# One comparison per visit instead of a product of two one-hots, in the counts stage of a graph kernel

### What does this kernel compute?

```python
msgs = feature[edge_src]                       # layer 0
neigh = jax.ops.segment_sum(msgs, edge_dst, num_segments=N_NODES)
h = jax.nn.relu((feature + neigh) @ W1 + b1)
...
agg = jax.ops.segment_sum(x[src], dst, num_segments=n)   # layer 2
deg = jax.ops.segment_sum(jnp.ones((src.shape[0],)), dst, num_segments=n)
mean_neigh = agg / jnp.maximum(deg, 1.0)[:, None]
```

### What does the change do?

The moving one-hot of a visit is made by one tensor-scalar operation: the column numbers 0 to 195 are compared with one key per partition and multiplied by one weight per partition. Key (`hi` times 4 plus the row modulo 4) and weight (2^-12, 1 or 0) are worked out once for all visits, before the stage; in the stage, those of 16 visits are copied to 32-bit floats, and 16 operations follow, one per visit. The tiles `ba_row`, `ba_hi` and `ba_packed` go, the moving tile is laid out visit by visit without interleaving, and TensorE waits for 8 visits at a time instead of 16.

```diff
@@ -468,6 +468,14 @@
             chain(ve.tensor_tensor(r, rows[:, j0:j1, :], nodeid[:, j0:j1].unsqueeze(2).to_broadcast([P, j1 - j0, P]), ALU.is_lt))
             chain(ve.tensor_reduce(some[:, j0:j1], r, AX.X, ALU.add))
         m = chain(ve.scalar_tensor_tensor(out=c.rp[:, 0:NB], in0=full[:], scalar=float(P), in1=some[:], op0=ALU.mult, op1=ALU.add))
+        upper, valid = (k2[:].rearrange("p i e -> p (i e)").bitcast(F16)[:, n * NVISV:(n + 1) * NVISV] for n in range(2))
+        chain(ve.tensor_scalar(c.row, c.row, -1.0, float(VR), ALU.max, ALU.min))
+        chain(ve.tensor_scalar(upper, c.row, float(CW), None, ALU.is_ge), ve.tensor_scalar(valid, c.row, 0.0, None, ALU.is_ge),
+              ve.scalar_tensor_tensor(out=c.hi, in0=c.hi, scalar=float(CW), in1=c.row, op0=ALU.mult, op1=ALU.add))
+        chain(ve.scalar_tensor_tensor(out=c.hi, in0=upper, scalar=-float(CW), in1=c.hi, op0=ALU.mult, op1=ALU.add),
+              ve.scalar_tensor_tensor(out=c.row, in0=c.row, scalar=VR - 1.0, in1=valid, op0=ALU.is_le, op1=ALU.mult))
+        chain(ve.tensor_scalar(upper, upper, 1.0 - LOW, LOW, ALU.mult, ALU.add))
+        chain(ve.tensor_tensor(c.row, c.row, upper, ALU.mult))
         edges.moves(0, EBATCH - 1 - ER)
         edges.last_moves()
         edges.batches(20, EBATCH - 1 - ER)
@@ -851,14 +859,12 @@
 
     def __init__(self, nc, c, ctx):
         self.nc, self.c = nc, c
-        self.row_hot = ctx.enter_context(nc.sbuf_tensor("ba_row", [P, 2, UV, VR, 2], BF16))
-        self.hi_hot = ctx.enter_context(nc.sbuf_tensor("ba_hi", [P, 2, UV, NB, 2], BF16))
-        self.packed = ctx.enter_context(nc.sbuf_tensor("ba_packed", [P, 2, UV, CW, 2], BF16))
-        self.mov = ctx.enter_context(nc.sbuf_tensor("ba_mov", [P, HOTS // 2, NB, CW, 2], BF16))
+        self.keys = ctx.enter_context(nc.sbuf_tensor("ba_keys", [P, 2, 2, UNIT], F32))
+        self.mov = ctx.enter_context(nc.sbuf_tensor("ba_mov", [P, HOTS, CCOL], BF16))
         self.sta = ctx.enter_context(nc.sbuf_tensor("ba_sta", [P, HOTS // 2, P, 2], BF16))
         self.stage = ctx.enter_context(nc.sbuf_tensor("ba_stage", [P, 2, NB * HALF], F32))
         self.ps = ctx.enter_context(nc.psum_tensor("ba_ps", [P, BANKS * 512], F32))
-        self.s_row, self.s_parts, self.s_hot, self.s_vis, self.s_evict, self.s_clear = (c.sem("ba_" + n) for n in ("row", "parts", "hot", "vis", "evict", "clear"))
+        self.s_keys, self.s_hot, self.s_vis, self.s_evict, self.s_clear = (c.sem("ba_" + n) for n in ("keys", "hot", "vis", "evict", "clear"))
         self.s_store = [c.sem(f"ba_store{k}") for k in range(2)]
 
     def start(self):
@@ -886,16 +892,14 @@
 
         ve, c = self.nc.vector, self.c
         u, visits = slice(par * UV, (par + 1) * UV), bass.DynSlice(t, UNIT)
-        row, hi, packed = self.row_hot[:, par, :, :, :], self.hi_hot[:, par, :, :, :], self.packed[:, par, :, :, :]
+        keys = self.keys[:, par, :, :]
         ve.wait_ge(self.s_hot, t + 1)
-        pairs_of_one_hots(ve, row, c.iota2, c.row[:, visits], VR, UV).then_inc(self.s_row, UNIT)
-        pairs_of_one_hots(ve, hi, c.iota2, c.hi[:, visits], NB, UV).then_inc(self.s_parts, UNIT)
-        ve.wait_ge(self.s_row, t + UNIT)
-        ve.scalar_tensor_tensor(out=packed, in0=row[:, :, 0:CW, :], scalar=LOW, in1=row[:, :, CW:VR, :], op0=ALU.mult, op1=ALU.add).then_inc(self.s_parts, UNIT)
+        ve.tensor_copy(keys, c.key[:, :, visits]).then_inc(self.s_keys, UNIT)
         ve.wait_ge(self.s_vis, t + UNIT)
         pairs_of_one_hots(ve, self.sta[:, u, :, :], c.iota2, c.lo[:, visits], P, UV)
-        ve.wait_ge(self.s_parts, t * 2 + 2 * UNIT)
-        ve.tensor_tensor(self.mov[:, u, :, :, :], hi.unsqueeze(3).to_broadcast([P, UV, NB, CW, 2]), packed.unsqueeze(2).to_broadcast([P, UV, NB, CW, 2]), ALU.mult).then_inc(self.s_hot, UNIT)
+        ve.wait_ge(self.s_keys, t + UNIT)
+        for k in range(UNIT):
+            ve.tensor_scalar(self.mov[:, par * UNIT + k, :], c.iota[:, 0:CCOL], keys[:, 0, k:k + 1], keys[:, 1, k:k + 1], ALU.is_equal, ALU.mult).then_inc(self.s_hot, 1)
 
     def registers(self, unit):
 
@@ -910,12 +914,12 @@
 
         pe = self.nc.tensor
         regs = self.registers(unit)
-        pe.wait_ge(self.s_hot, t + 2 * UNIT + 1)
         for k in range(UNIT):
             if k % UV == 0:
+                pe.wait_ge(self.s_hot, t + UNIT + 1 + k + UV)
                 pe.wait_ge(self.s_clear, needed[(par * UNIT + k) // UV] & TABLE)
             u = par * UV + k // 2
-            pe.matmul(self.ps[:, bass.DynSlice(regs[k], CCOL)], self.sta[:, u, :, k % 2], self.mov[:, u, :, :, k % 2].rearrange("p h d -> p (h d)"), start=False, stop=True, skip_group_check=True).then_inc(self.s_vis, 1)
+            pe.matmul(self.ps[:, bass.DynSlice(regs[k], CCOL)], self.sta[:, u, :, k % 2], self.mov[:, par * UNIT + k, :], start=False, stop=True, skip_group_check=True).then_inc(self.s_vis, 1)
 
     def quad_ends(self, b):
 
@@ -2929,7 +2933,8 @@
         c.first = ctx.enter_context(ExitStack())
         place_first_weights(c, lambda n, shape: c.first.enter_context(nc.sbuf_tensor(n, shape, F32)))
         with ExitStack() as k:
-            c.hi, c.row, c.lo = (k.enter_context(nc.sbuf_tensor(n, [P, NVISV], F16)) for n in ("hi", "row", "lo"))
+            c.lo, c.key = (k.enter_context(nc.sbuf_tensor(n, shape, F16)) for n, shape in (("lo", [P, NVISV]), ("key", [P, 2, NVISV])))
+            c.hi, c.row = c.key[:, 0, :], c.key[:, 1, :]
             with ExitStack() as e:
                 edges = EdgeTerms(nc, c, a, e)
                 index = index_loads(nc, c, a["src"], a["dst"], a["edge_weight"], lambda n, shape, dt: e.enter_context(nc.sbuf_tensor(n, shape, dt)))
```

### Where does the old version spend its time?

How to read it: one execution, slowest core, us unless ns; L and a number is a source line. 1 busy time by engine, 2 the same in 40 slices (tenths; PEclk the granted TensorE clock), 3 DMA queues, 4 the chain that set the end, 5 groups by cost and what they waited for, 6 DMA issues and landing times. The chain is left out here.

```text
span 6204.2 us, 94157 instructions
## 1 busy us (share of the span) xinstructions
PE 4180.3 (67%) x26748; PEld 2890.9 (47%) x26749; DVE 3563.2 (57%) x4995; ACT 1538.6 (25%) x2987; POOL 2664.3 (43%) x2304
## 2 busy tenths in 40 slices
PE   4666544569946666666666666666666643799999
PEld 2334433459923333333333333333333332798888
DVE  3305789888765565565655555655655555995000
ACT  2343344621200011122222222333333333111000
POOL 3320375069654544544444445444444413783000
PEclk8678675679967777788777778877777765899999
DMA  5455552446432222333333334333443442567887
GB/s 156 138 159 137 171 214 115 171 177 231 166 113 59 82 79 86 103 102 103 104 105 114 114 113 125 122 119 121 132 127 121 128 158 85 187 230 253 300 300 264
DMA packets 594217, 912.44 MB, mean 147 GB/s; under 512 B 107139, under 2 KB 519186, under 8 KB 574861
## 3 DMA queue, kind: packets, MB, share of 16 engines
q1 hardware_dynamic: 412752, 521.23, 25.2%
q10 hardware_dynamic: 117359, 250.68, 11.1%
q0 software_dynamic: 63984, 139.16, 8.7%
HBM read 608.73 MB, written 311.95 MB: 148 GB/s over the span
## 5 line engine op out<-in xcount | busy, mean ns | idle before, releaser
L1806 POOL DMA_INDIRECT at_qg<-q_d,at_slot x1616 | 1577.5, 976 | 1770.4 <-DVE at_S L2191 1238.9
L1016 PE MATMUL bw_ps<-bw_mov,bw_sta 128*128 128x392 bf16 x7056 | 1812.6, 376 | 572.8 <-issue 472.4
L1016 PEld LDWEIGHTS bw_ps<-bw_mov,bw_sta 128*128 128x128 bf16 x7056 | 668.5, 106 | 1115.7 <-issue 912.1
L2110 PE MATMUL at_psk<-at_kp,at_hot 128*128 x4848 | 673.1, 244 | 605.5 <-issue 365.3
L2110 PEld LDWEIGHTS at_psk<-at_kp,at_hot 128*128 128x128 bf16 x4848 | 461.1, 105 | 1008.9 <-issue 836.5
L2185 DVE TENSOR_TENSOR at_qg<-at_qg,at_psk 128x816 f32<-128x816 f32 (+1 forms) x303 | 275.0, 908 | 1057.8 <-remote 896.2
L843 DVE TENSOR_TENSOR bw_mov<-bw_ps,lo 128x3136 bf16<-128x3136 f16 x294 | 524.6, 1784 | 223.5 <-remote 104.1
L1038 ACT COPY xall<-bw_ps 128x392 f32<-128x392 f32 x520 | 251.8, 484 | 1563.2 <-PE bw_ps L1016 722.0
L918 PE MATMUL ba_ps<-ba_mov,ba_sta 128*128 128x196 bf16 x2368 | 383.0, 331 | 345.8 <-issue 143.4
L999 DVE TENSOR_TENSOR bw_sta<-bw_raw,kw 128x1024 bf16<-128x1024 bf16 x882 | 555.5, 686 | 0.0
L1596 PE MATMUL at_p3t<-tile,room 128*128 128x256 f32 (+1 forms) x2450 | 525.1, 376 | 4.6 <-ACT room L1179 4.6
(11 more groups left out here) (555 smaller groups left out, 5251.9 us busy)
## 6 DMA issues: line engine op xcount, KB each, us to landing
tile<-adw_d SPq DMA_DIRECT2D x23, 6272.0 KB, 18.7
adw_d<-xall ACTq DMA_DIRECT2D x65, 1568.0 KB
adj_d<-ba_stage ACTq DMA_DIRECT2D x50, 1568.0 KB, 5.2
l0raw<-adj_d SPq DMA_DIRECT2D x50, 1568.0 KB, 6.5
tile<-adj_d SPq DMA_DIRECT2D x50, 1568.0 KB, 6.5
adw_d<-bw_stage ACTq DMA_DIRECT2D x33, 1568.0 KB
at_rel<-rel_d SPq DMA_DIRECT2D x101, 512.0 KB
et_attr<-in_edge_attr SPq DMA_DIRECT2D x48, 1024.0 KB
```

Of the source, the lines that this page charges most:

```text
L1016: ins = pe.matmul(self.ps[:, bass.DynSlice(place, WCOL)], self.sta[:, k, u // 2, :, u % 2], self.mov[:, u // 2, :, u % 2], start=False, st ...
L1806: pool.indirect_dma_start(out=self.rows[:, ring, b, :], out_offset=None, in_=self.q_d[:, :], in_offset=bass.IndirectOffsetOnAxis(ap=self.s ...
L2110: ins = pe.matmul(ps_k[:, at:at + KW], hot[:, par, sum(ROUNDS[:r]) + u, :], kp[:].rearrange("p j k n -> p (j k n)")[:, bass.DynSlice(place ...
```

### What were the times without the change?

| | us |
|---|---|
| time, median of 3 runs (lowest, highest) | 6190.32 (6187.79, 6194.56) |
| profiled execution's time, its span | 6205.96, 6204.2 |
| busy over the span: TensorE, VectorE, GpSimd, ScalarE | 4180.3, 3563.2, 2664.3, 1538.6 |
| counts stage: first and last matmul start | 539.6, 1254.8 |
| counts stage: VectorE idle before the stationary one-hots, of it until TensorE | 112.0, 101.1 |
| counts stage: TensorE idle before its matmuls until the product, until a slot is cleared | 133.7, 68.7 |
| counts stage: ScalarE idle before evictions until TensorE | 399.3 |
| last wait of VectorE before the stage, for TensorE | 152.8 |

### What was predicted before the run?

The prediction took VectorE to pace the counts stage and summed +6 us (VectorE's work), -10 us (earlier TensorE start) and +27 us (GpSimd contention) to +23 us, 6213 us, 8 times in 10 between 6150 and 6275 us.

### What happened to the run time?

New time over old: 1.0257, so slower.

The kernel after takes 6357.19 us (median of 9 runs, 6291.38 to 6374.76), against 6188.73 us before (10 runs, 6176.48 to 6203.97): ratio 1.0257, 95% interval 1.0226 to 1.0289. It is slower by about 2.6%, and lies above the predicted range. Its runs spread more than those of before.

What follows compares the result with a forecast made beforehand.

Steps and rivals of the forecast that it cites:

- Who paces the stage: Counts stage: VectorE sets the pace, 3.59 us per undisturbed unit of 16 visits, and gains or losses pass to the end.
- The cost of a comparison: Counts stage, VectorE: 0.10 to 0.16 us per comparison of 196 elements, 1.6 to 2.6 us for 16, likeliest 2.4.
- VectorE gains nothing: +6 us: Counts stage: 2.46 us a unit removed, 2.5 us added with the copy; +0.04 us x 148 = +6 us.
- The overlap of 0.08 us between neighbours: VectorE: neighbouring operations overlap by 0.08 us, as a product of 1.79 us is followed after 1.71 us.
- the 0.18 to 0.24 us before it: VectorE: length of one comparison of 196 elements before subtracting the overlap, about 0.18 to 0.24 us.
- The slope of 0.30 ns an element: VectorE: pace per element from two 2-byte tensor-scalar rows, (733 - 619) / 384 = 0.30 ns.
- a gain or loss of VectorE in full, times 148: Counts stage: VectorE's change per unit, +0.04 us, counted whole over 148 units, passed to the end by a barrier.
- Contention with GpSimd: Counts stage, 908 to 1025 us, where GpSimd multiplies: 18 operations a unit instead of 5 lose time, about +27 us.
- The count of units: Stretch where GpSimd multiplies: VectorE gets through 7 or 8 fewer units, at 3.6 us each.
- The earlier start of TensorE: Counts stage: TensorE may start after 8 visits instead of 16, put at -10 us.
- The preparation of keys and weights: Before the counts stage: new work on the tables falls into VectorE's idle 152.8 us and is free.
- The other side: Counts stage: a comparison costs only 0.12 us, saving 52 us, kernel about 6150 us; faster by over 0.2% given 0.29.

### Why was the prediction wrong?

**Main cause.** The kernel is slower because each of the 2368 small comparisons costs VectorE 0.241 us from start to start, of which only 0.05 us is its 196 columns and 0.19 us is fixed. Sixteen of them take 3.86 us where the four operations they replace take 2.46 us, and a unit of 16 visits goes from 3.59 to 5.08 us on the engine that sets the pace. When the per-partition weight alone was replaced by a constant, which makes each comparison 0.180 us and a unit 4.10 us, the kernel took 6232.17 us, a ratio of 1.0055 to before instead of 1.0257.

**Who paces the stage: right.** The prediction took VectorE as the pacing engine and let the result go through to the end. TensorE's waits for the moving one-hots rose from 133.7 to 394.1 us, and the last matmul of the stage starts 153.4 us later, of 163.6 us in the whole span. TensorE's matmuls became longer too, 356 ns in the mean instead of 331, at a granted clock of 0.54 instead of 0.71 between 545 and 660 us (means between its two levels, 0.5 for 1.2 GHz and 1 for 2.4 GHz). But there it waited for VectorE between its groups, so its own pace did not set that of the unit.

**The cost of a comparison: this step failed.** It was put at 0.10 to 0.16 us, likeliest 2.4 us for 16, so that "VectorE gains nothing: +6 us". It measured 0.241 us and 3.86 us for 16; with the copy 3.95 instead of 2.5. That is a surplus over before of 1.49 us a unit, 220 us over 148 units, against the 6 us of the sum. The overlap of 0.08 us between neighbours was right (16 comparisons of 0.31 us at the shortest follow each other after 0.241); the 0.18 to 0.24 us before it was not. Two things went wrong in it. The slope of 0.30 ns an element came from two long rows of different kinds, one with a per-partition operand (733 ns for 2048 elements) and one with constants only (619 ns for 1664); the runs give 0.26 ns. With that slope the row with one operand alone gives 733 - 0.26 x 1852 = 251 ns for 196 elements, close to what a comparison with one per-partition operand measured (251 ns at the shortest, 262 in the median). The larger part is the second per-partition operand, for which no row of before was read: 0.180 us with one, 0.240 us with two, and the second arithmetic operation itself is free (comparison alone and comparison times a constant both 0.180 us). Over 2368 operations 0.06 us is 142 us, and taking it away brought 125 us.

The Trainium skill, "Perfetto Trace Analysis", section "Optimizing Scalar/DVE Operations", gives about 60 ns of access overhead per VectorE operation on SBUF. The runs agree that a part of the cost is fixed per operation, but not with that size: from start to start it is 0.13 us with one per-partition operand and 0.19 us with two, and the measurement decides. The Trainium skill, "VectorE: DVE Perf Modes", section "The DRAIN you can't avoid", says that a semaphore after each operation costs nothing extra. The trace agrees: eight comparisons with one signal took 0.241 us each, as those with eight signals.

**Why 220 us of work became about 168 us: a second step that failed.** The prediction counted a gain or loss of VectorE in full, times 148. Before, VectorE's 3.59 us a unit was not fully used: 448 visits in 115 us are 4.11 us a unit early in the stage, and late in it a unit took 4.51 us; VectorE waited 101.1 us for TensorE, and TensorE in turn 68.7 us for cleared slots.

An estimate from the two traces adds the stage up. The 715.2 us before are 531 us of units at 3.59, 47 us lost beside the gate, and 137 us of such slack. The 876.7 us after are 752 us of units at 5.08, 64 us lost beside the gate, and 60 us lost in a stretch between 727 and 836 us in which TensorE did only 155 visits (last section). So VectorE's work adds 220 us, the gate 17 and that stretch 60, and 137 us of slack are used up. The 752 us of VectorE's work alone are more than the whole stage before; the 60 us are not explained. With 3.86 us put in, the prediction's own sum would give 6190 + 220 - 10 + 27 = 6427 us, 70 us too much. The kernel with the weights replaced by a constant shows the slack too: at 4.10 us a unit, 0.51 us x 148 = 75 us more work than before, the time rose by only about 0.55% or 34 us.

**Contention with GpSimd: right in kind, too large.** The prediction expected small operations to lose to GpSimd's, at +27 us. They did get slower (16 comparisons in 18.14 us against 3.9), but GpSimd's operations were held up less in turn and its stretch shrank from 129 to 92 us. By visits done, the stretch costs 129 - 292/16 x 4.51 = 47 us before and 92 - 88/16 x 5.08 = 64 us after, 17 us more. The count of units missed more than the sum: 5.5 instead of 18.25 are almost 13 fewer, where the prediction had 7 or 8, but the stretch ends 37 us sooner. With the gate left out, the kernel after came to 6289.14 us and the kernel before to 6145.04 us: 144 us apart, so most of the loss needs no gate. The Trainium skill, "SBUF — State Buffer", section "Who interferes with whom", says that where an operation of VectorE with two inputs in SBUF meets one of GpSimd that reads SBUF, the one issued second waits until the first has finished. The trace of before agrees with that, where a product of 1.79 us took 5.86 us and ended 1.65 us behind the GpSimd operation it had met.

**The earlier start of TensorE: nothing that shows.** It was put at -10 us. With the wait put back to 16 visits the ratio was 1.0256 against 1.0257. The intervals are about 13 and 19 us to either side, so 10 us are not ruled out, but where VectorE is the pacing engine, no gain is expected from an earlier start of its consumer.

**The preparation of keys and weights: right.** Its 12.2 us fell into VectorE's wait for TensorE, which shrank from 152.8 to 140.06 us.

**The other side.** The strongest counter-case, a comparison of 0.12 us and about 6150 us, missed by the same term: it is half of what one comparison costs.

### What carries over to other kernels?

Cutting one wide operation into many narrow ones is priced by the fixed cost per operation from start to start, and that cost depends on the form: here 0.13 us with one per-partition operand and 0.19 us with two, against 0.26 ns a column. At 196 columns the faster pace per column (0.26 ns, against 1.71 us / 3136 = 0.55 ns of the wide product) is worth little: 16 narrow comparisons (3.86 us) lost to one wide product of 3136 elements with three small helpers (2.46 us). Take the price from a row with the same number of per-partition operands, and look for slack in the other engines before multiplying a gain or loss by the number of units.

### What did the runs show of the hardware that was not expected?

- A second per-partition operand of a tensor-scalar operation costs 0.060 us (0.240 against 0.180 us at 196 columns); a second arithmetic operation with a constant and a signal to another engine cost nothing that can be measured.
- GpSimd's operations took less time beside the new operations of VectorE: the sum of 784 elements 1.94 us in the mean, against 3.29 us beside the old ones. Whether the length or the kind of VectorE's operations does this is not shown; beside comparisons of 0.18 us each it took 2.24 us, so shorter is not always better.
- Between 727 and 836 us of the profiled execution of the kernel after, TensorE did only 155 visits, about 49 us of work at the pace of 5.08 us. Its matmuls came one by one, many 1.40 us apart, while the GpSimd gathers ran, and VectorE waited for it. At that pace 343 visits fit into these 109 us, so some 60 us are lost there. Two such rows of TensorE's timeline:

```profile
751.15 0.32 PE L922 MATMUL ba_ps<-ba_mov,ba_sta 128*128 128x196 bf16 x1 [1.08 <-issue]
752.55 0.32 PE L922 MATMUL ba_ps<-ba_mov,ba_sta 128*128 128x196 bf16 x1 [1.08 <-issue]
```

  In the same window the kernel before did 352 visits, the kernel after without the gate 254, that with a constant for the weight 258, and that with the wait put back to 16 visits 186. So the split wait is not its cause. The profile names nothing that TensorE waited for there, and the cause stays open. It may be behind the wider spread of the runs after. It is not the main loss: with a constant for the weight, 258 visits at 4.10 us a unit still leave some 43 of the 109 us lost, against 60, so of the 125 us won back there only some 17 (an estimate) can come from this stretch.
